# Self attentions that split their later batches between the groups, and a last cross attention with shares by tokens

**Profile.** The page is one execution under the profiler, slowest core; times in us unless marked ns, Lnnn a source line. Parts: engine busy times, 40 slices in busy tenths (PEclk is TensorE's granted clock), DMA queues, the critical chain, the costliest instruction groups (busy, mean ns, idle before and its releaser), DMA issues. The chain is left out here.

```text
span 6518.5 us, 87980 instructions
## 1 busy us (share of the span) xinstructions
PE 4949.7 (76%) x28696; PEld 2644.0 (41%) x28751; DVE 4054.7 (62%) x13645; ACT 3212.1 (49%) x4800; POOL 2525.0 (39%) x1306
## 2 busy tenths in 40 slices
PE   3888899999568677667677666669855858888877
PEld 2444533333224344444444444446632532333325
DVE  3556344444535599999999999822352556666642
ACT  1532022222125499899899888812112413555551
POOL 1000155545310389889889877720111031000000
PEclk8999999999769688778777766679977978999988
DMA  5300100000043111101001100030015313231200
GB/s 114 42 1 0 34 11 3 9 1 1 5 78 41 59 31 32 34 24 35 27 24 28 30 14 14 9 88 1 1 24 89 46 39 70 41 61 31 41 11 27
DMA packets 174713, 206.76 MB, mean 32 GB/s; under 512 B 48804, under 2 KB 156076, under 8 KB 171436
## 3 DMA queue, kind: packets, MB, share of 16 engines
q1 hardware_dynamic: 150268, 160.56, 10.9%
q10 hardware_dynamic: 23984, 40.54, 4.2%
HBM read 144.68 MB, written 55.49 MB: 31 GB/s over the span
## 5 line engine op out<-in xcount | busy, mean ns | idle before, releaser
L1281 DVE MAX8 l_candidates<-psum 128x8 f32<-128x95 f32 (+1 forms) x4352 | 888.0, 248 | 132.1 <-PE psum L1095 131.3
L1108 PE MATMUL psum<-ident,l_probs 128*128 128x128 f32 (+1 forms) x3328 | 655.3, 354 | 369.6 <-ACT l_probsT L1198 342.2
L1011 POOL TENSOR_TENSOR l_below<-l_exps,l_signs 128x1601 f32<-128x1601 f32 x256 | 801.1, 3129 | 302.8 <-ACT l_signs L1214 296.7
L1018 POOL TENSOR_TENSOR l_probs<-l_exps,l_kept_signs 128x1601 f32<-128x1601 f32 x256 | 801.6, 3131 | 1.9 <-ACT l_kept_signs L1221 1.9
L1108 PEld LDWEIGHTS psum<-ident,l_probs 128*128 128x128 f32 (+1 forms) x3328 | 505.6, 183 | 556.4 <-ACT l_probsT L1198 442.9
L3910 ACT ACTIVATE l_ring<-psum 128x512 f32<-128x512 f32 (+1 forms) x832 | 468.1, 596 | 312.3 <-PE psum L3849 311.5
L3989 DVE TENSOR_REDUCE l_maxima<-psum 128x2 f32<-128x800 f32 (+1 forms) x512 | 481.3, 986 | 153.7 <-PE psum L3815 152.3
L1969 POOL TENSOR_TENSOR l_sums<-l_sums,l_ring 128x1024 f32<-128x1024 f32 x192 | 450.9, 2349 | 285.0 <-ACT l_ring L2087 283.4
L1095 PE MATMUL psum<-l_ks,l_qs 96*128 96x512 bf16 (+1 forms) x1024 | 318.9, 453 | 269.1 <-ACT l_exps L1241 268.1
L2087 ACT ACTIVATE l_ring<-psum 128x1024 f32<-128x1024 f32 (+1 forms) x208 | 213.0, 1024 | 611.5 <-PE psum L2049 611.5
L1241 ACT ACTIVATE l_exps<-psum,l_negmax 128x1601 f32<-128x1601 f32 x256 | 408.7, 1596 | 148.0 <-DVE l_negmax L1273 146.4
(11 more groups left out here) (603 smaller groups left out, 9190.3 us busy)
## 6 DMA issues: line engine op xcount, KB each, us to landing
l_ks<-l_k_parts SPq DMA_DIRECT2D x384, 50.0 KB, 2.0
l_ks<-l_k_parts SPq DMA_DIRECT2D x96, 200.1 KB, 7.0
l_k_parts<-l_parts SPq DMA_DIRECT2D x144, 128.0 KB
l_ks<-l_k_parts ACTq DMA_DIRECT2D x54, 256.0 KB, 8.6
l_q_parts<-l_parts SPq DMA_DIRECT2D x96, 128.0 KB
l_ctx_rows<-ctx_dram SPq DMA_DIRECT2D x8, 1536.0 KB
l_qs<-l_q_parts ACTq DMA_DIRECT2D x36, 256.0 KB, 16.0
l_v_kept<-l_v SPq DMA_DIRECT2D x4, 1872.0 KB, 6.5
```

What stands on the lines that cost most here:

```text
L1011: pool.tensor_tensor(best.below[:, 0:M], best.exps[:, n % EXPS], bufs.signs[:], ALU.mult).then_inc(below_ready, 1)
L1018: pool.tensor_tensor(best.probs[:, n % 2], best.exps[:, n % EXPS], bufs.kept_signs[:], ALU.mult).then_inc(probs_ready, 1)
L1108: last = t_.transpose(core.psum[0:r, 4 * BANK + j * P:4 * BANK + (j + 1) * P], best.probs[:, n % 2, (kt + j) * P:(kt + j) * P + r], core.i ...
L1281: vec.max(bufs.candidates[:, n % 2, i * BEST:(i + 1) * BEST], core.psum[:, c:c + w]).then_inc(segment_step, 1)
```

**Starting point.**

- time, median of 3 runs: 6522.18 us (6514.44 to 6531.85)
- profiled execution, its own time: 6520.27 us
- span of the profile: 6518.5 us
- TensorE matmul busy: 4949.7 us (76%)
- VectorE busy: 4054.7 us (62%)
- ScalarE busy: 3212.1 us (49%)
- GpSimd busy: 2525.0 us (39%)
- mean TensorE clock granted: 0.846 of full speed
- DMA, mean over the span: 32 GB/s

**Reference program.**

```python
# first sublayer of layer 0, its attention
qkv = (ln(x) @ qkv_w + qkv_b)                       # -> q, k, v of 16 heads
scores = jnp.einsum('bhqd,bhkd->bhqk', q, k) / 4
scores = jnp.where(causal, -jnp.inf, scores)
attn = jnp.einsum('bhqk,bhkd->bhqd', softmax(scores), v) @ out_w + out_b
# layer 1: q, k and v through a compressed state of 64 features, same causal softmax
# layer 3: window of 128 tokens, and 4 more heads over 64 pooled chunks, then a gate
# layer 3, cross attention with a context of 1601 tokens
qh, kh, vh = q @ Wq + bq, k @ Wk + bk, v @ Wv + bv  # heads of 16
out = softmax(qh kh^T / 4) vh
return out @ Wo + bo
```

**Modification.**

- The split stage handles the first batch only, without the loads. The split of batch 1 comes into the plan ahead of the first group, that of batches 2 and 3 between the scores of groups; there ScalarE makes the high part, VectorE the rest, GpSimd the middle and the low part, and ScalarE issues the stores.
- The first batch's loads go in two halves, of 8 heads each: the first at the start on two queues, the second after two of batch 1's pieces are stored.
- The shifted scores rotate over three PSUM banks instead of two; the values use one bank instead of two; the turned maxima go through the rotating slots and are copied by VectorE instead of ScalarE.
- Weights that are needed later are loaded by SyncE during the attention; the row of ones for the keys is written by GpSimd in the attention; the masks are copied in the load stage.
- In the last cross attention the sums come out by tokens (4 narrow products), the reciprocal is taken of 128x16 elements, copied wide, spread back over partitions by TensorE in a new item, and multiplied there.

```diff
-                pieces = [piece for b in range(B) for piece in column_pieces(core, wk, xT[:, b], k_parts, b, bk) + column_pieces(core, wq, xT[:, b], q_parts, b, bq)]
-                split_stage(core, pieces, S, len(pieces) // B, loads(0))
-            self_attention_stage(core, stacks, loads, [causal_kind(mask, maskT, v, o)] * (HEADS // 4))
+                pieces = [column_pieces(core, wk, xT[:, b], k_parts, b, bk) + column_pieces(core, wq, xT[:, b], q_parts, b, bq) for b in range(B)]
+                split_stage(core, pieces[0], S)
+            self_attention_stage(core, stacks, loads, [causal_kind(mask, maskT, v, o)] * (HEADS // 4), pieces, [
+                (wo[:], matrix(w["L0_attn_out_w"])), ...
...
-    plan = [("load", 1, r) for r in range(len(moves[1]))] + scores(0) + [("negative", 0, 0)] + scores(1)
+    made = lambda b: [("piece", b, i) for i in range(len(pieces[b]))]
+    plan = with_stores(made(1)[:2] + scores(0) + [("negative", 0, 0)] + among(scores(1), made(1)[2:]))
     for g in range(G):
         units = kind_of(g).units
         side = scores(g + 2) if g + 2 < G else []
+        b, p = divmod(g, QUADS)
+        if b + 2 < B and p >= 1:
+            coming = made(b + 2)
+            side = with_stores(among(side, coming[len(coming) * (p - 1) // (QUADS - 1):len(coming) * p // (QUADS - 1)]))
...
-        coming = [("load", g // QUADS + 1, r) for r in range(len(moves[1]))] if g % QUADS == 0 and 1 <= g // QUADS < B - 1 else []
+        coming = [("load", g // QUADS + 1, r) for r in range(len(moves[1]))] if p == 0 and b + 1 < B else []
...
+            def _(pool):
+                pool.memset(ks[ROWS:, 0], 1.0).then_inc(ones_ready, 1)
...
+                        pool.wait_ge(item_taken, items.at["piece", b, i])
+                        pool.tensor_copy(part_of(m, MIDDLE, r, n), rest_of).then_inc(middle_ready, 1)
+                        pool.wait_ge(middle_ready, m)
+                        pool.tensor_tensor(part_of(m, LOW, r, n), rest_of, part_of(m, MIDDLE, r, n), ALU.subtract).then_inc(low_ready, 1)
...
-                    if e >= 2:
-
-                        pe.wait_ge(exp_ready, e - 1)
-                    bank = core.bank(4 + e % 2)[0:r, 0:unit.heads * width]
+                    if e >= 3:
+
+                        pe.wait_ge(exp_ready, e - 2)
+                    bank = core.bank(4 + e % 3)[0:r, 0:unit.heads * width]
...
+                    elif what == "store":
+                        m = split.at[g, i]
+                        _, r, n, _, to = pieces[g][i]
+                        act.wait_ge(low_ready, m)
+                        for part in range(PARTS):
+                            act.dma_start(to[part], part_of(m, part, r, n)).then_inc(stored[(m - 1) % TURNS], 16)
+                        if m == TURNS:
+                            for to_, of_ in follow:
+                                act.dma_start(to_, of_).then_inc(loaded_0, 16)
...
-                        last = t_.matmul(bank[:, 0], sum_rows[:], held[:], start=True, stop=True)
+
+                        for t in range(TT):
+                            last = t_.matmul(bank[:, 0, 4 * t:4 * t + 4], held[:, t * P:(t + 1) * P], sum_rows[:].rearrange("p (j n) -> p j n", j=4)[:, :, 0],
+                                             start=True, stop=True)
+                    elif what == "spread":
+
+                        pe.wait_ge(share_ready, g + 1)
+                        for t in range(TT):
+                            last = t_.matmul(bank[:, 0, t * P:(t + 1) * P], wide_recip[:, t], core.ident[:], start=True, stop=True)
...
-                            dve.wait_ge(normalised, g)
-                        last = vec.reciprocal(recip[:], bank[:, 0])
+
+                            dve.wait_ge(share_ready, g)
+                        last = vec.reciprocal(recip[:], bank[:, 0, 0:4 * TT].rearrange("p (t j) -> p t j", j=4))
+                    elif what == "spread":
+                        vec.tensor_tensor(oT[:, g % QUADS], held[:], bank[:, 0], ALU.mult).then_inc(normalised, 1)
```

More of the change, by code:

```diff
@@ L1682, in quad_plan @@
             side.insert(3, ("share", g - 1, 0))
+            side.insert(6, ("spread", g - 1, 0))
         later = []
@@ L2267, in l0_ffn, with split_stage @@
                                                                     op0=ALU.mult, op1=ALU.add))
-def split_stage(core, pieces, n_max, after, loads):
+def split_stage(core, pieces, n_max):
     nc = core.nc
@@ L2448, in causal_kind, with self_attention_stage @@
                       [(kt, kt, TT - kt, [(kt, maskT)]) for kt in range(TT)], v, out)
-def self_attention_stage(core, stacks, loads, kinds):
+def self_attention_stage(core, stacks, loads, kinds, pieces, extra):
     nc = core.nc
@@ L2462, in self_attention_stage, with with_stores, among @@
     moves = [loads(b) for b in range(B)]
+    FIRST = 8
+    begin = [(to[:, 0:FIRST], of[:, 0:FIRST]) for to, of in moves[0] if to.shape[1] > FIRST]
+    follow = [(to[:, FIRST:], of[:, FIRST:]) if to.shape[1] > FIRST else (to, of) for to, of in moves[0]]
+    TURNS, BEHIND = 2, 4
+    n_max = max(n for _, _, n, _, _ in pieces[1])
+    def with_stores(entries):
+        out, waiting = [], []
+        for place, entry in enumerate(entries):
+            if entry[0] == "piece" and len(waiting) == TURNS:
+                out.append(waiting.pop(0)[1])
+            out.append(entry)
+            if entry[0] == "piece":
+                waiting.append((place + BEHIND, ("store", *entry[1:])))
+            while waiting and waiting[0][0] <= place:
+                out.append(waiting.pop(0)[1])
+        return out + [store for _, store in waiting]
+    def among(entries, others):
+        out = list(entries)
+        for j in reversed(range(len(others))):
+            out.insert(len(entries) * (j + 1) // (len(others) + 1), others[j])
+        return out
     scores = lambda g: [("scores", g, i) for i in range(len(kind_of(g).items))]
-    plan = [("load", 1, r) for r in range(len(moves[1]))] + scores(0) + [("negative", 0, 0)] + scores(1)
+    made = lambda b: [("piece", b, i) for i in range(len(pieces[b]))]
+    plan = with_stores(made(1)[:2] + scores(0) + [("negative", 0, 0)] + among(scores(1), made(1)[2:]))
     for g in range(G):
@@ L2488, in self_attention_stage @@
     plan += [("output", G - 1, 0)]
-    items, units, sums = Counted(), Counted(), Counted()
+    items, units, sums, split = Counted(), Counted(), Counted(), Counted()
     for what, g, i in plan:
-        if what in ("scores", "output"):
+        if what in ("scores", "negative", "output", "piece"):
             items.add(what, g, i)
+        if what == "piece":
+            split.add(g, i)
         elif what == "shifted":
@@ L2514, in self_attention_stage, with part_of @@
+            loaded, below_loaded, stored = (loaded_0, loaded_1), (below_loaded_0, below_loaded_1), (stored_0, stored_1)
             slot = lambda n: core.psum[:, (n % 2) * 2 * BANK:(n % 2 + 1) * 2 * BANK]
+            loads_before = lambda b: 16 * (len(follow) if b % 2 == 0 else 0)
+            stored_of = lambda b, turn: 16 * PARTS * len([m for name, m in split.at.items() if name[0] <= b and (m - 1) % TURNS == turn])
+            def part_of(m, part, r, n):
+                return parts[0:r, (m - 1) % TURNS, part, 0:n]
@@ new lines, in _ @@
+                sp.wait_ge(extra_loaded, 16 * len(extra))
+            @block.gpsimd
+            def _(pool):
+                pool.memset(ks[ROWS:, 0], 1.0).then_inc(ones_ready, 1)
+                pool.wait_ge(ones_ready, 1)
+                for what, b, i in plan:
+                    if what == "piece":
+                        m = split.at[b, i]
+                        _, r, n, _, _ = pieces[b][i]
+                        rest_of = left[0:r, (m - 1) % TURNS, 0:n]
+                        pool.wait_ge(item_taken, items.at["piece", b, i])
+                        pool.tensor_copy(part_of(m, MIDDLE, r, n), rest_of).then_inc(middle_ready, 1)
+                        pool.wait_ge(middle_ready, m)
+                        pool.tensor_tensor(part_of(m, LOW, r, n), rest_of, part_of(m, MIDDLE, r, n), ALU.subtract).then_inc(low_ready, 1)
+                        last_of_second = (b, i) == (1, len(pieces[1]) - 1)
+                        if r < P or last_of_second:
+                            pool.wait_ge(low_ready, m)
+                        if last_of_second:
+                            pool.memset(ks[ROWS:, 1], 1.0).then_inc(ones_ready, 1)
+                            pool.wait_ge(ones_ready, 2)
+                pool.wait_ge(low_ready, split.count)
@@ L2545, in score_item, with piece @@
                     last.then_inc(item_ready, 1)
+                def piece(b, i):
+                    n = items.at["piece", b, i]
+                    if n >= 3:
+                        pe.wait_ge(item_taken, n - 2)
+                    multiply = pieces[b][i][0]
+                    multiply(slot(n)[:, 0:BANK]).then_inc(item_ready, 1)
                 def output(g):
```

(38 more changed lines are left out.)

169 lines of the change are left out of this document (91 added, 78 removed).

**After the run.** Faster: a run takes 1.6% less time than it did.

The kernel after takes 6422.31 us, the median of four runs (6413.05 to 6429.58), against 6523.85 us for the kernel before beside it. The ratio is 0.9838, with a 95% interval of 0.9822 to 0.9853: 101.5 us less. The profiled execution has a span of 6427.9 us, 90.6 us less than before. In that execution a stretch that the change does not touch, most of the layer 1 cross attention, took 2,056 us, while it took 2,037 to 2,047 us in the profiles of before and of the six experiments; that alone is as much as the 11 us by which the profiled pair shows less than the times.

A forecast was written before the change was run, and what follows sets the result against it. Bound where the change acts first by a chain through memory, then TensorE. Heads and load stages save 162 us, groups take back all but 77 net, the last cross attention adds 15: 6430 us, range 6355 to 6490.

The forecast's parts named there:

- Heads: Self attentions, first piece to first exponential: about 57 us instead of 101 in the first, saving 44, 44 and 60 us.
- Load stages: Stages ahead of the self attentions: late loads and fills save an estimated 8 us in the first, 3 in each other.
- Pieces in the groups: Self-attention groups: 28 pieces of batches 2 and 3 at 2.8 us, with ScalarE waits and store issues, cost about 80 us.
- Loads against the maxima's transfer: Group 0 of the self attentions: batch 1's loads meet the small transfer of maxima, costing 20 us over three stages.
- Third bank: Shifted scores in the self attentions: a third PSUM bank gives back 15 us from TensorE's waits on exponentials.
- Last cross attention: 14 reciprocals of 3358 ns go (22.5 us of TensorE waits), narrow products and spread cost about 1 us a group: 15 us saved.
- ScalarE in order: ScalarE waits for GpSimd before every in-order store, holding up each of 42 moved pieces 5 us more: about 6,640 us.

**Why the prediction was right, and where its steps were off.**

The prediction said 6430 us, 6355 to 6490; the kernel took 6422.31 us. Most of the time came from where it was forecast, the heads of the three self attentions (a head is the stretch from the first piece, one product of a batch's queries or keys cut into three bf16 parts, to the first exponential; the groups are the rest of the attention). But steps beside it were off and cancelled, so that the total came within 8 us is in part luck.

The main cause: the kernel before stood waiting ahead of the first exponentials of each self attention, for the first batch's bytes and for a fill. Two undone parts show it. With the first batch loaded whole before the first scores, the kernel took 6463.35 us instead of 6422.31, and its three heads were 45.3 us longer. With the ones in the keys' rows filled by VectorE in the load stage again, it took 6463.01 us, and its three load stages were 42 us longer. Each is worth about 40 us of the 101.5. What the change is named for is worth little: with the pieces of batches 2 and 3 split ahead of the groups the kernel took 6426.5 us, as the heads grew by 74.9 us and the groups shrank by 60.0.

- Heads. The prediction had 148 us saved over the three (44, 44 and 60), from four pieces, half of the loads and the rows of maxima. The traces show 157.0 us (46.9, 45.9, 64.2). This step held; half of the loads, put at 13 us, is 15.1, 13.1 and 17.1 us. Of the 157.0, the 28 pieces of batches 2 and 3 are 74.9 us and the half of the loads that was put off 45.3 us. The other 36.8 us go with batch 1's split and loads, which left the head too; they were not run by themselves, and the groups without the pieces of batches 2 and 3 grew by as much (38.5 us).
- Load stages. The prediction put an estimated 8, 3 and 3 us on late loads and fills together. This is the step that failed by most: the fill alone is about 40 us. By its rows it took 13.71, 13.71 and 17.12 us for three partitions in the three load stages, which wait for it; with it put back the kernel took 43 us more and the stages were 12.3, 14.7 and 15.1 us longer. The estimate of 14 us for the three had no row behind it. What sets the fill's length is the 16384 or 20480 elements in each partition, not the number of partitions, and the stage ended when it ended. The late weights showed nothing of their own.
- Pieces in the groups. The prediction charged 28 pieces at 2.8 us, about 80 us. A piece taken out of the groups gave 2.1 us, 60.0 us in all. In the split stage it costs 2.7 us. So moving them gains the difference, 15 us by the traces, and nothing that the times could tell from zero. A piece is not hidden: of its 2.1 us, 1.5 us is TensorE's own busy time (558.9 us in the groups with the pieces, 515.6 without), the rest is longer waits.
- Loads against the maxima's transfer. The prediction had 20 us for three stages, because the loads of batch 1 meet the small transfer that carries the negative maxima to the queries. With the pieces of batches 2 and 3 left out of the groups, TensorE's waits for that transfer grew by 22 us (49.8 to 71.6 us): mechanism and size were right for that kernel. In layer 3 TensorE stood up to 6.5 us at a stretch for transfers of 4 KB while loads took 76.7% of the DMA engines. In the change itself these waits grew by 3 us only (to 52.6); with the pieces in the groups it is the waits for ScalarE's exponentials that grew, from 29.0 to 59.1 us, and for those the prediction had only its two in-order waits a piece. In all, the groups took back 98.5 us where it had 85 (80 and 20, less the 15 of the third bank).
- Third bank. The prediction had 15 us back, from TensorE's waits on exponentials. But in the kernel before, TensorE's shifted scores waited for exponentials 6.5 us in all three stages together, so there were no 15 us to win. With two banks each for shifted scores and values the groups were 6.8 us longer and the waits for exponentials 61.6 us instead of 59.1: with three banks the wait stands before the values instead. Both the size and the place were off, and the times (6438.19 us, 12 us more by ratio) cannot tell.
- Last cross attention. Predicted 15 us; the stage is about 6 us shorter, 932.3 and 934.6 us with the old form and 927.4 us in the mean with the new. The sum of this term was wrong: 22.5 us of TensorE's waits for the reciprocal, less 1 us for each of 16 groups, is 6.5 us and not 15. Both parts were near: the waits went, and TensorE was busy 16 us longer at least (781.1 and 782.5 us with the old form, 798.0 to 810.8 us with the new). The 14 reciprocals it counts are those up to 6320 us; the stage has 16, and its last copy of the values is at 6354 us.
- ScalarE in order, the strongest way to the other side. It did not come: with the stores on SyncE the kernel took 6400.2 us, 22 us less, and 42 pieces at 5 us would have been 210. The self attentions explain 6 of the 22 us. The rest lies outside the edit, where the same matmuls ran faster, in part at a higher granted clock; why stays open.

The sum closes, within what such means can tell. The heads' 157.0 us, 42.6 us for the stretches ahead of them (68.0, 1461.4 and 2800.5 us before, against 54.1, 1449.1 and 2784.2 us in the mean of the change and five variants without that fill), 98.5 us back in the groups, 4.5 us back behind the last self attention (191.2 us against 195.7 in the mean of all seven with the new attention) and 6 us from the last cross attention make 102.6 us; measured were 101.5 us. In the one profiled pair the stretches ahead of the heads gave only 29.4 us, and the span fell by 90.6 us.

**What to carry to other kernels.**

Ask of work that moves under a loop what engine it needs: where that engine is already full, the move only swaps places (60.0 us for 74.9 here), while a load cut in two so that compute starts on its first half gains the other half outright (45 us here). Read a barrier stage by its longest instruction, whatever its partition count: a fill of three partitions was worth about 40 us. If GpSimd takes such a fill over, look at what VectorE does meanwhile: here a cast of 0.17 us took 6.95. Before a bank or a faster instruction is credited with a wait, add up that wait in the rows: 6.5 us of it cannot give 15. And when large loads are spread under the loop, look for the small transfer that the loop waits for.

**What the runs showed of the hardware.**

Instructions that no edit touches took different times from kernel to kernel. The stretch from the layer 1 to the layer 3 attention lasted 2777.5 to 2795.1 us in the change and five experiments, whose instructions there are the same, and the layer 1 cross attention 2,037 to 2,056 us in all eight kernels. Effects under some 15 us of a 6,400 us kernel could be read only in their own stretch of the trace. Part of it is TensorE's clock: the stretch of 99 matmuls ahead of the layer 1 split took 36.3 us at a mean granted clock of 0.78 in six of the eight kernels, and 31.96 and 31.66 us at 0.91 and 0.92 in the other two (the fill put back, and the stores on SyncE).

The stage behind the layer 3 attention ran slower although its instructions are the same. TensorE's busy time (the number behind the comma) and granted clock (third from the right) in the stretch before it and in the stage, in the change:

```profile
5130.00:5162.00 32.00, 25.29 (x219) 13.71 (x221) 9.95 (x25) 13.42 (x25) 0.00 (x0) 0.85 0.01 2
5162.00:5184.00 22.00, 18.67 (x52) 13.91 (x52) 9.02 (x21) 1.21 (x3) 0.00 (x0) 0.50 0.00 1
```

In the stage itself (the second row) it is a granted clock of 0.50, the 1.2 GHz level, over the whole of it, with 18.67 us of matmuls. Before, the same 52 matmuls took 11.82 us at a mean of 0.78. In the stretch ahead of it TensorE worked 25.29 of 32 us in the change and 25.92 of 32 before, at a mean clock of 0.85 and 0.84, so these rows do not show why the level fell in one and held longer in the other. From the last copy of the values to ScalarE's next table load it took 22.9 us instead of 18.2.

While GpSimd filled 3x8192 elements, a VectorE cast of 128x16 elements took 6.95 us and ended with the fill, where the ones before and after it took 0.17 to 0.18 us. In layer 3, beside a fill of 3x10240 elements, such a cast took 8.44 us. A subtraction of the same size just before it, inside the same fill, took 0.18 us, so not every instruction is held. It is the same in the change and in the five variants in which GpSimd makes this fill, and absent where VectorE made it in the load stage.

VectorE's fill of 3x16384 elements has a row of 13.71 us, but 3.47 us of idle time without a wait stand before it, and 4.33 us before the row of 17.12 us for 3x20480. From the end of VectorE's instruction before it to the end of the fill it is 17.2 and 21.5 us.
